# A pre-norm transformer layer on eight cores: both norms' tiles transposed by DMA instead of TensorE

### What is the reference?

```python
def attn(x, Wq, Wk, Wv, Wo):           # WIN = 512, 16 heads of 128
    q, k, v = (einsum('bsi,oi->bso', x, W) for W in (Wq, Wk, Wv))
    q, k = rope(q), rope(k)
    # block n of queries sees blocks n-1 and n of the keys
    mask = (j > i) & (j <= i + WIN)
    out = softmax(where(mask, q k^T * HD**-0.5, -inf)) v
    return einsum('bsi,oi->bso', out, Wo)

def ffn(x, W0, bias0, W1, bias1):      # float16 activations
    D = gelu(x @ W0.T + bias0).astype(float16)
    return (D @ W1.T + bias1).astype(float16)

x = x + attn(layernorm(x), Wq, Wk, Wv, Wo)
x = x + ffn(layernorm(x), W0, bias0, W1, bias1)
```

### Which lines change?

The first norm's tile, once normalised in `lnb`, is transposed by one DMA transpose on SyncE's queue (128 x 2048, SBUF to SBUF) straight into `ln1T`. The second norm's tile, stored to DRAM as before, is transposed by two DMA transposes (128 x 1024 each) from DRAM straight into `xop`; `l2b` and its loads are gone. TensorE, VectorE and ScalarE lose the transposes and the copies out of PSUM. The readers wait for the DMA's semaphores instead, and the keys at which tiles are transposed are set anew. Tiles 8 to 15 are issued together after the last output projection, ahead of the FFN's stores on the same queue.

```diff
-NTWO = 12
 TR_KEY = ([-20, -15, -10, -5] + [4 * t for t in range(8)]
           + [32, 37, 42, 47, 52, 58, 64, 70])
-TR_GAP = [0] * NTWO + [3] * (NT0 - NTWO)
...
-L2T_ITEM = [max(4 * t + 12, 20 + 2 * t) for t in range(8)]
-L2T_KEY = [4 * (NPROJ + w) for w in L2T_ITEM]
+L2T_KEY = [4 * (NPROJ + max(4 * t + 8, 20 + t)) for t in range(8)]
...
-T_TSUM = table([(0, L2T_KEY[7] + 4)])
+T_TSUM = table([(0, L2T_KEY[7] + 12)])
...
                 if u == 0:
-                    tn.wait_ge(fs["sTe0"], 4 * b + 4)
-                    tn.wait_ge(fs["sTe1"], 4 * b + 4)
+                    for j in range(4):
+                        tn.wait_ge(sTd[j], 16 * (b + 1))
...
             act_rstd(sc, t)
             if t >= 2:
-                sc.wait_ge(fs["sTr"], 2 * t - 2)
+                sc.wait_ge(sTd[(t - 2) % 4], 16 * ((t - 2) // 4 + 1))
...
+        def sp_ln1t(s, t):
+            b, j = divmod(t, 4)
+            s.wait_ge(fs["sLn"], t + 1)
+            s.dma_start_transpose(
+                ln1T[b][:, :].rearrange("p (k c) -> p k c", k=16)[
+                    :, :, j * 128:(j + 1) * 128],
+                lnb[t % 2][:]).then_inc(sTd[j], 16)
...
-        def load_l2(s, t):
+        def load_xop(s, t):
             s.wait_ge(sLs[t % 2], 16 * (t // 2 + 1))
-            if t < 2:
-                s.wait_ge(fs["sRope"], NPAIR)
-            else:
-                s.wait_ge(fs["sL2T"], 2 * (t - 1))
-            s.dma_start(l2b[t % 2][:], l2_sp[t * 128:(t + 1) * 128, :]
-                        ).then_inc(sLL[t % 2], 16)
+            for r in range(2):
+                s.dma_start_transpose(
+                    x_dst(t, r), l2_sp[t * 128:(t + 1) * 128,
+                                       r * 1024:(r + 1) * 1024]
+                ).then_inc(sXe[t // 8], 16)
...
             if part == 0:
-                v.wait_ge(fs["sXeA"], 8 * (tp + 1))
-                v.wait_ge(fs["sXeD"], 8 * (tp + 1))
+                v.wait_ge(sXe[tp], 16 * 16)
...
                 for q in range(Q0, Q1):
+                    for t in T_TR.get(q, ()):
+                        sp_ln1t(s, t)
                     for r in T_SW.get(q, ()):
                         sp_swap(s, r)
...
-                    for t in T_LL.get(q, ()):
-                        load_l2(s, t)
-                for t in range(8, 10):
-                    load_l2(s, t)
+                    for t in T_L2T.get(q, ()):
+                        if t == 0:
+                            s.wait_ge(fs["sRope"], NPAIR)
+                            s.wait_ge(fs["sPV"], NGRP)
+                        load_xop(s, t)
+                s.wait_ge(fs["sItem"], NPROJ + NWO)
+                for t in range(8, 16):
+                    load_xop(s, t)
                 for u in range(NU1):
                     tp, m = divmod(u, 32)
-                    if 10 + u < 16:
-                        load_l2(s, 10 + u)
...
                 for q in range(Q0, NQ):
-                    for r in range(2):
-                        for t in T_TR[r].get(q, ()):
-                            pe_transpose(tn, t, r)
...
-                    for t in T_L2T.get(q, ()):
-                        l2_transpose(tn, t)
                 for u in range(NU1):
                     f1_unit(tn, u)
-                    if u < 8:
-                        l2_transpose(tn, 8 + u)
```

More of the change, by code:

```diff
@@ L109 @@
 T_RA = table((r, k + 1) for r, k in enumerate(R_KEY))
[L110 to L113, removed]
+T_TR = table(enumerate(TR_KEY))
 T_ST = table((t, k - 5) for t, k in enumerate(TR_KEY))
@@ L124 @@
              for t in range(16))
-T_LL = table((t, max(wq(t) + 28, L2T_KEY[t] - 12 if t < 2 else
-                     L2T_KEY[t - 2] + 4)) for t in range(8))
 T_L2T = table(enumerate(L2T_KEY))
-T_L2E = table((t, k + 1) for t, k in enumerate(L2T_KEY))
-T_TSUM = table([(0, L2T_KEY[7] + 4)])
+T_TSUM = table([(0, L2T_KEY[7] + 12)])
 Q0, Q1 = -26, NQ + 32
@@ L241, in build_nc @@
            at("gst1", [128, 4 * 896], F16, 202752)]
-    l2b = [at(f"l2b{j}", [128, D], F16, 188416 + j * 4096) for j in range(2)]
     b1t = at("b1t", [128, D], F32, 73728)
@@ L280, in sems @@
                     for j in range(n)]
+        sTd = sems("sTd", 4)
         sX, sXp = sems("sX", 3), sems("sXp", 3)
@@ L284, in build_nc @@
         sSw, sOst, sOT, sWo = sems("sSw", 3), sems("sOst", 4), sems("sOT", 2), sems("sWo", 4)
-        sXw, sYs, sLs, sLL = sems("sXw", 4), sems("sYs", 4), sems("sLs", 2), sems("sLL", 2)
+        sXw, sYs, sLs, sXe = sems("sXw", 4), sems("sYs", 4), sems("sLs", 2), sems("sXe", 2)
         sW0L, sW1L = sems("sW0L", 3), sems("sW1L", NW1)
@@ L465, in act_norm @@
                           bias=nmr[:, t % 2:t % 2 + 1]).then_inc(fs["sLn"], 1)
[L467 to L475, removed]
         def act_item(sc, i):
@@ L540, in dve_chain @@
                             -1.0, None, OP.mult).then_inc(fs["sNm"], 1)
[L542 to L545, removed]
         def rope_cols(r):
@@ L764, in y_bias @@
                 OP.add).then_inc(fs["sYb"], 1)
-        def l2_transpose(tn, t):
-            tn.wait_ge(sLL[t % 2], 16 * (t // 2 + 1))
-            for r in range(2):
[L769 to L778, removed]
         def f1_prod(tn, u, which, first, lhs, rhs_blk, last):
@@ L859, in f1_gelu @@
                           ).then_inc(fs["sF1A"], 1)
[L861 to L864, removed]
         def x_dst(t, r):
@@ L905, in f1_gsum @@
                          ).then_inc(fs["sGsum"], 1)
[L907 to L910, removed]
         def x_tsum(v, tp, part):
@@ L1006, in _ @@
                         sp_l2store(s, t)
-                    for t in T_LL.get(q, ()):
-                        load_l2(s, t)
-                for t in range(8, 10):
-                    load_l2(s, t)
+                    for t in T_L2T.get(q, ()):
[6 more added lines that the diff above has]
+                    load_xop(s, t)
                 for u in range(NU1):
                     tp, m = divmod(u, 32)
-                    if 10 + u < 16:
-                        load_l2(s, 10 + u)
                     if u == 20:
-                        s.wait_ge(fs["sL2T"], 32)
                         s.wait_ge(sYs[0], 64)
@@ L1115, in _ @@
             def _(tn):
+                tn.wait_ge(fs["sCst"], 16)
                 for q in range(Q0, NQ):
-                    for r in range(2):
-                        for t in T_TR[r].get(q, ()):
-                            pe_transpose(tn, t, r)
                     if 0 <= q < 4 * NPROJ:
@@ L1144, in _ @@
                         act_norm(sc, t)
-                    for t in T_TE[1].get(q, ()):
-                        act_tevac(sc, t)
                     for i in T_EV.get(q, ()):
@@ L1156, in _ @@
                         act_norm2(sc, t)
[L1157 to L1161, removed]
                 sc.wait_ge(fs["sB0"], 16)
@@ L1168, in _ @@
                     sc.copy(ts1[:], bank(u, "X")).then_inc(fs["sF1A"], 1)
-                    if 1 <= u <= 8:
-                        x_evac_a(sc, 7 + u)
                     if u == 0:
@@ L1211, in _ @@
                 for q in range(Q0, Q1):
-                    for t in T_TE[0].get(q, ()):
-                        dve_tevac(v, t)
                     for t in T_ST.get(q, ()):
@@ L1239, in _ @@
                         dve_chain(v, NT0 + t)
[L1240 to L1243, removed]
                     if q in T_TSUM:
@@ L1265, in _ @@
                         f1_gsum(v, u - 1)
-                    if 1 <= u <= 8:
-                        x_evac_v(v, 7 + u)
                     if 10 <= u < 14:
```

### What did one profiled run look like?

How to read it: one execution, slowest core, us unless ns; L and a number is a source line. 1 busy time by engine, 2 the same in 40 slices (tenths; PEclk the granted TensorE clock), 3 DMA queues, 4 the chain that set the end, 5 groups by cost and what they waited for, 6 DMA issues and landing times.

```text
span 2999.6 us, 47881 instructions; the slowest of 8 cores (2969.4 to 2999.6 us)
## 1 busy us (share of the span) xinstructions
PE 2841.1 (95%) x16704; PEld 1501.4 (50%) x16704; DVE 1662.2 (55%) x3339; ACT 847.2 (28%) x1558; POOL 212.4 (7%) x285
## 2 busy tenths in 40 slices
PE   4899999999999999989999999999799997599998
PEld 3566666666666654434444444444344443244443
DVE  5655555555555564546665656666445554445555
ACT  5655544544445442223222222222000000000000
POOL 1110000000000000000000000000130000131000
PEclk9999999999999999999999999999899998799999
DMA  8461313313132557677677777786876678956676
GB/s 233 130 107 32 71 29 70 70 31 70 29 70 64 120 172 247 214 207 172 159 164 179 166 163 165 179 183 165 226 222 196 196 216 245 223 169 190 198 213 217
DMA packets 123405, 462.80 MB, mean 154 GB/s; under 512 B 12196, under 2 KB 53156, under 8 KB 99748
## 3 DMA queue, kind: packets, MB, share of 16 engines
q0 software_dynamic: 37904, 166.74, 29.8%
q1 hardware_dynamic: 76692, 259.44, 25.7%
q10 hardware_dynamic: 8576, 33.56, 4.0%
HBM read 472.27 MB, written 109.05 MB: 194 GB/s over the span
## 4 chain that ended last, share of the span: by engine, by line
PE 87%; DMA 8%; issue 2%; DVE 1%; ACT 1%; SPq 0%; DVEq 0%; POOL 0%; ACTq 0%; POOLq 0%
PE pk L784 25%; PE pk L824 23%; PE pk L356 16%; PE pk L348 9%; PE pk L378 7%; DMA aq<-g_sp 4%; PE pk L440 2%; PE ptr L418 2%; PE pk L401 1%; DMA w1s<-w_l 1%; DMA l2b<-l_sp 1%; DMA xb<-x_ctx 1%; PE pk L404 1%; DMA g_sp<-gst 1%; DMA es<-er 1%
## 5 line engine op out<-in xcount | busy, mean ns | idle before, releaser
L824 PE MATMUL pk<-w1s,aq 128*128 128x512 f16 x3584 | 794.8, 385 | 81.1 <-DMA aq<-g_sp 56.8
L824 PEld LDWEIGHTS pk<-w1s,aq 128*128 128x128 f16 x3584 | 353.2, 99 | 522.6 <-issue 114.7
L784 PE MATMUL pk<-xop,w0r 128*128 128x512 f16 x2048 | 475.1, 380 | 0.0
L969 DVE TENSOR_TENSOR eb<-eb,pk 128x512 f32<-128x512 f32 x396 | 271.4, 687 | 301.8 <-PE pk L824 301.7
L784 PE MATMUL pk<-xop,w0s 128*128 128x512 f16 x1536 | 364.5, 380 | 3.7 <-DVE w0s L890 3.3
L784 PEld LDWEIGHTS pk<-xop,w0r 128*128 128x128 f16 x2048 | 200.5, 98 | 240.8 <-issue 1.9
L499 ACT ACTIVATE pb<-pk,sm 128x512 f16<-128x512 f32 x256 | 176.0, 687 | 273.2 <-DVE sm L584 271.0
L784 PEld LDWEIGHTS pk<-xop,w0s 128*128 128x128 f16 x1536 | 150.4, 98 | 187.6 <-issue 8.7
L378 PE MATMUL pk<-wo,oT 128*128 128x512 f16 x1024 | 229.2, 381 | 4.8 <-DVE yb L612 4.8
L584 DVE TENSOR_REDUCE sm<-pk 128x1 f32<-128x512 f32 x256 | 177.2, 692 | 27.4 <-DVE pk L579 1.4
L508 ACT COPY pt<-ptr 128x512 f16<-128x512 f16 x256 | 149.7, 585 | 84.5 <-PE ptr L418 84.1
(11 more groups left out here) (95 smaller groups left out, 3056.3 us busy)
## 6 DMA issues: line engine op xcount, KB each, us to landing
aq<-g_sp SPq DMA_DIRECT2D x50, 1792.0 KB, 9.0
w0r<-w_l POOLq DMA_DIRECT2D x64, 1024.0 KB, 12.1
g_sp<-gst SPq DMA_DIRECT2D x64, 896.0 KB, 5.3
w1s<-w_l POOLq DMA_DIRECT2D x76, 512.0 KB, 12.4
es<-er SPq DMA_DIRECT2D x144, 128.0 KB, 2.3
xb<-x_ctx POOLq DMA_DIRECT2D x17, 1024.0 KB, 6.8
yb<-x_ctx SPq DMA_DIRECT2D x16, 1024.0 KB, 7.1
y_sp<-yb SPq DMA_DIRECT2D x16, 1024.0 KB, 10.2
```

Of the source, the lines that this page charges most:

```text
L784: ins = tn.matmul(bank(u, which), lhs[:, k, :], xblk(tp, rhs_blk)[:, k * 512:(k + 1) * 512], start=(first and k == 0), stop=(k == 7), skip ...
L824: ins = tn.matmul(bank(u, which), aq[u % 2][:, c:c + 128], w1blk(p0 + k, bblk), start=(first and k == 0), stop=(k == nk - 1), skip_group_c ...
L969: v.tensor_add(c, c, bank(u, bk)).then_inc(fs["sF2E"], 1)
```

### How fast was the old version?

| | |
|---|---|
| time, median of 3 runs | 3006.99 us |
| profiled execution's own time | 3001.11 us |
| its span (slowest of 8 cores) | 2999.6 us (2969.4 to 2999.6) |
| TensorE matmul busy | 2841.1 us, 95% |
| TensorE weight load | 1501.4 us, 50% |
| VectorE | 1662.2 us, 55% |
| ScalarE | 847.2 us, 28% |
| GpSimd | 212.4 us, 7% |
| hardware DMA queue q1 | 259.44 MB, 25.7% of 16 engines' span |
| software DMA queue q0 | 166.74 MB, 29.8% |

### Faster or slower?

Change in run time: +2.7%.

The kernel after takes 3088.3 us (median; 3078.12 to 3090.3) and is slower: 1.0267 times the time before, 95% interval 1.0229 to 1.0306, some 80 us. (Medians of one launch series can hold executions in which a die ran at a lower clock; ratios here leave those out, so I go by ratios.) The profiled execution took 3078.12 us, its slowest core, core 7, 3076.6 us.

A forecast was written before the change was run, and what follows sets the result against it. Tile supply (loads, normalised tiles, DMA) was taken to bound the first 160 us, TensorE the rest. From 3007 us, 28 gained at most, 12 lost on first-norm tiles and 10 at the FFN's store gave about 3000 us, range 2968 to 3110.

The forecast's parts named there:

- the price of a first-norm tile on the DMA: Start-up: 512 KB more per first-norm tile through the loaded DMA, about 50 us of DMA time, mostly hidden; 12 us lost.
- The pace by two buffers: First norm: two buffers, 8.8 us landing and a 2.1 us norm allow a tile per 5.5 us, near the present pace.
- The gain of 7 us from the first norm's last eight tiles: First norm: of 20 tiles the early ones fall among idle time; taking the last eight's transposes off TensorE gives about 7 us.
- the mechanism that was named: FFN start: sixteen transpose issues for tiles 8 to 15 stand in SyncE's queue before the first activation store; 10 us lost.
- the 25 there was slack for: FFN start: the activations have two buffers, so their first store can be late by about 25 us.
- The other side: Whole kernel: slower by over 2%, chance 0.34, most strongly if a DMA transpose is far slower than a plain copy.
- The prediction's way to slower: Both norms: 6 us of queue per 128x1024 block, first-norm tiles every 12 us, first activation store some 70 us late; near 3130 us.
- the upper side: Whole kernel: the range above 3000 us, up to 3110, kept wide because no trace showed a DMA transpose.
- the central sum: Whole kernel: 3007 - 28 + 12 + 10, about 3000 us.
- its main case: Start-up: 10 MB more of first-norm tiles at some 210 GB/s, about 50 us of DMA time, most of it hidden.

### Why was the prediction wrong?

**Main cause.** The 20 DMA transposes of the first norm's tiles take the sixteen DMA engines about 5 us each (3.6 to 6.9 over the cores), some 97 us in all on the slowest, in a start-up that already needs the same engines for the input tiles and the first weights. Before, the engines had room (0.61 busy from 80 to 120 us); after, they are full from the start to 200 us (0.88 to 1.19 in each stretch), and the projections of the second head pair start 65.5 us later on the slowest core (262.9 us instead of 197.4; 236 to 291 us over all cores, where it was 194 to 198). With the first norm's transposes alone put back on TensorE the kernel took 1.0028 times the time before. With the transpose replaced by a plain copy of the same tile on the same queue, one to one, it took 1.0027 times, and with that copy made four times over, 5.2 us of engine time a tile and nothing transposed, 1.0220 times, with the second head pair at 250 to 268 us, where the cores whose transposes took about as much (4.6 to 5.6 us a tile) began it at 255 to 270: the engine time accounts for it.

**The step that failed: the price of a first-norm tile on the DMA.** The prediction put 12 us on it, from 10 MB more at some 210 GB/s, about 50 us of DMA time most of which would be hidden, and from a tile every 5.5 us as two buffers and 8.8 us of landing would allow. The term measured about 65 us. The bytes were right (10.5 MB), the rate was not: the 210 GB/s are what the trace before moved of plain transfers (196 to 267 GB/s in the windows of its first 120 us), and they were used for a transpose. A plain copy of 512 KB in 4 KB runs cost 1.4 us of all engines, in 256-byte runs 2.5 us, the transpose 4.9 us on the slowest core and 3.6 to 6.9 over all. At 97 us instead of 50 the room was used up. The first 160 us before, in which its twenty tiles came, had some 50 us of it: 160 us less the sum of share times length over its windows, about 110 us. This room is a rough measure: the copy in 256-byte runs took 49 us of it, and the second head pair still began 20 to 25 us later. Tiles came every 10.3 us (first norm at 14.1 us, twentieth at 209.7 us), where they came every 6.8 before.

**The pace by two buffers was the wrong limit.** With four buffers the norm waited 10.0 us for a free one (with two, 114.1 on the same core), and the kernel took 1.0293 times the time before, no better than with two. TensorE waited for the transposes as long as with two, 109.8 us against 114.3.

**The gain of 7 us from the first norm's last eight tiles** did not show: TensorE then has idle time anyway (from 120 to 200 us it was busy for 44 us of 80).

**The second norm: the mechanism that was named is there, its price too small.** Forecast: 14 us of transposes and 6.8 us of load waits gone, 10 us lost to sixteen issues in front of the first activation store, a gain of about 11. Measured with the second norm's part alone: a loss of about 8 us (ratio 1.0028, 1.0004 to 1.0051), so that this part of the sum was off by some 19 us and had the wrong sign. The queue was held for 52 us rather than the 25 there was slack for; ScalarE waited 31.4 us for the store, and TensorE 19.9 us behind it, twice the 10 forecast. In the output projection the seven or so microseconds of eight tiles' transposes were given back as a longer wait of TensorE on VectorE's residual add, 13.3 us instead of 4.8, because VectorE, in program order, stood 9.0 us at the block sums until the last transposes had landed; the prediction had no term for that.

**The other side was named, and given the smaller chance.** The prediction's way to slower, a transpose much dearer than a copy, is what happened: a tile every 10.3 us where it gave 12, the first activation store held up for 52 us where it gave 70. That the sizes are so near is partly luck. It counted 6 us of SyncE's queue for each half of a tile, and SyncE was held 6.0 us for a whole one; and with four plain copies a tile, SyncE held for only 2.5 us, the loss was back, so the hold is not what sets it. The 3130 us that it gave do not follow from its own terms either (3007 - 28 + 20 x 6 + 70 is about 3170), and they lay above the range's end of 3110. The measured 3088 us fall inside the range because the upper side was left wide; the central sum of 3000 missed them by 88 us. No trace of before held a DMA transpose; the prediction filled the gap with a copy's rate in its main case and kept the dearer transpose as the exception.

**TensorE's clock** went the same way: in the stretches from 80 to 200 us the mean granted clock was 0.70 to 0.79, where it was 0.87 to 1.00 before. While TensorE stood idle for 23.4 us up to 110.7 us it fell to 0.50, the lower of the two levels, 1.2 GHz, and from 120 to 125 us, with TensorE at work again, it was 1.00. With four plain copies a tile it was 0.73 to 0.84, with one 0.84 to 1.00, so in these runs it follows the gaps. It has the smaller part of the 65 us: up to the second head pair's first matmul the first pair's projections took 116.0 us of TensorE's time instead of 108.5, while its idle time grew from 56.8 to 136.9 us (core 7; the first difference, 7.5 us, is an estimate of the clock's part).

### What carries over to other kernels?

Before work moves from an engine to the DMA, count it in time of the sixteen engines, not in bytes, and hold it against the DMA share of that very stretch: 97 us of transposes did not fit into the 50 us that the start-up had free, while the second norm's transposes, in stretches with more room (DMA share about 0.7 before), cost the kernel about 8 us on balance. Swapping the doubtful transfer for a plain one of the same bytes, once and several times over, separates what it does from what it weighs. And a buffer wait at the head of a list does not show that buffers are short: where the transfer behind it is limited by throughput, more buffers take the wait from the list and leave the time as it was.

### What did the runs show of the hardware?

A DMA transpose is not as cheap as a copy. SBUF to SBUF it took 3.6 to 6.9 us of all sixteen engines for 512 KB in the full start-up, depending on the core; 524,288 bytes / 3.6 us = 146 GB/s at best, 76 at worst, where the plain copy in 4 KB runs took 1.4 us. From DRAM, in a stretch where only SyncE's queue is active, it does better (kernel after, 1438 to 1446 us; packets, MB, share of 16 engines):

```profile
DMA packets 6094, 1.51 MB, mean 189 GB/s; under 512 B 6094, under 2 KB 6094, under 8 KB 6094
...
q1 hardware_dynamic: 6094, 1.51, 105.4%
```

Every packet is under 512 bytes, and the engines are full at 189 GB/s, about 2.9 us of them for 512 KB (an estimate: 105.4% of 8 us for 1.51 MB). Whether the other source or the absence of other traffic makes it cheaper there was not separated. The Trainium skill, "Advanced Engine Details and Errata", section "X-Bar Transpose (TRN2)", says that transpose DMAs are as fast as regular ones and expects 350 to 400 GB/s. These rows do not agree: 189 GB/s here and 76 to 146 in the start-up. The Trainium skill, "DMA: Bandwidth & Descriptors", section "Latency and other measured facts", has 261 GB/s for a transpose with a non-contiguous middle dimension; that too is above what was measured.

Issuing one also holds the queue. A plain 512 KB load took SyncE 0.32 us before; transposes took it this long (ns: min/median/max), the first norm's in the first line, the second's in the second:

```profile
L582 SPq DMA_TRANSPOSE ln1T<-lnb x20: 1591/6018/21010, 16.3 to 211.8; - x20
L628 SPq DMA_TRANSPOSE xop<-l_sp x32: 1227/1794/9878, 1214.5 to 1444.0; - x32
```

Whatever follows in that queue stands behind it, as the FFN's first activation store did for 52 us.
